# Embedding of a vision tower: token weights sent in sixths, norm rows and positions spread by TensorE

### Which function is being tuned?

```python
# x: [32, 16, 768] patches
h = einsum('bnd,de->bne', x, tok_W) + tok_b + pos_emb        # [32, 16, 192]
h = concatenate([cls_tok, h], axis=1)                        # [32, 17, 192]
def _layernorm(x, eps=1e-5):
    return (x - mean(x)) / sqrt(var(x) + eps)
def layer0_attention(x):                                     # x = _layernorm(h)
    n = _layernorm(x) * ln1_g + ln1_b                        # the first norm with weights
    x = x + performer_attention(n)                           # 12 heads, 64 random features
    x2 = _layernorm(x) * ln2_g + ln2_b
    return x + gelu(x2 @ W1 + b1) @ W2 + b2
h = h + layer0_attention(_layernorm(h))
h = h + layer0_moe(_layernorm(h))      # shared expert, 8 experts, top 2
h = h + layer1_attention(_layernorm(h))  # spiking attention
h = h + layer1_moe(_layernorm(h))      # common expert, 8 experts, top 1
```

### Which lines change?

- `keep_warm` at the start has 3 groups of 8 matmuls instead of 11.
- The token weights come in six transfers, each issued just ahead of the patches of the same sixth; one semaphore counts both.
- The five norm rows (960 values) land in one partition. TensorE multiplies a row of ones with them, in three products of 320 columns, which puts them on 119 partitions in PSUM, and ScalarE copies them to `row_sb`.
- Class token, 16 positions and the bias are 18 rows. GpSimd builds a matrix of zeros and ones (`place_of`), and one product for each tile starts the tile's PSUM sum with the right row on each partition.
- The first four sixths are multiplied as before; the last two tile by tile, so the tiles end one after another.
- ScalarE copies each tile from PSUM to `h`; VectorE does statistics and first factors of a tile as it comes.

```diff
@@ -34,7 +34,7 @@
 BLOCKS = [(0, BLK), (BLK, T - BLK)]
 XT_BLOCKS = [(0, BLK), (BLK, TP - BLK)]
 WIDE = T - BLK
-WARM = (11, 1, 7, 6, 11)
+WARM = (11, 1, 7, 6, 3)
 LN_EPS = 1e-5
 FEATURE_EPS = 1e-4
 GW = FC * D
@@ -109,7 +109,7 @@
     return TT if t < NT - 1 else TAIL
 
 
-def tower_kernel(nc, patches, tok_w, tok_b, cls_pos, proj, rows, router_w, router_b, sw, ge,
+def tower_kernel(nc, patches, tok_w, cls_pos, proj, rows, router_w, router_b, sw, ge,
                  a1_main, a1_rem, a1_col, a1_row, moe_b2, out, caps=(160, 128)):
 
     CAP = caps
@@ -204,10 +204,8 @@
         patch_sb = sb("patch_sb", [128, KT, TP])
         tokw_sb = sb("tokw_sb", [128, KT, D])
         patch_end = place[0]
-        tokb_sb = sb("tokb_sb", [TT, D])
-        patch_row = sb("patch_row", [TT, GROUP])
-        is_patch = sb("is_patch", [TT, 1])
-        clspos_sb = sb("clspos_sb", [TT, D])
+        clspos_sb = sb("clspos_sb", [TOKENS + 1, D])
+        place_of = sb("place_of", [TOKENS + 1, TT])
         head_of = sb("head_of", [128, 2, 2 * FEATURES])
         vaug = sb("vaug", [TT, NT, HEADS, 32])
         veps2 = sb("veps2", [TT, 2, NT])
@@ -226,6 +224,8 @@
         ctx_t = sb("ctx_t", [128, HEADS // 4, TP])
         rden = sb("rden", [TT, NT, HEADS])
         top_a = place[0]
+        staged = qkf[0:1, :, :, :].rearrange("p a w n -> p (a w n)")
+        rows_row, ones_row = staged[:, 0:5 * D], staged[:, 5 * D:5 * D + TT]
         place[0] = patch_base
         am = sb("am", [TT, 3, 2, NT, TT])
         assert place[0] <= patch_end
@@ -305,10 +305,10 @@
 
 
         patch_in = [sem(f"patch_in{i}") for i in range(KT)]
-        tok_in = sem("tok_in"); clspos_in = sem("clspos_in"); rows_in = sem("rows_in")
+        clspos_in = sem("clspos_in"); rows_in = sem("rows_in")
         proj_in = sem("proj_in"); router_in = sem("router_in"); b2_in = sem("b2_in")
         w_in = [sem(f"w_in{i}") for i in range(RING)]; a1_in = sem("a1_in"); a1bn_in = sem("a1bn_in")
-        ones_ready = sem("ones_ready"); patch_rows = sem("patch_rows"); const = sem("const"); zeroed = sem("zeroed"); zero_stored = sem("zero_stored")
+        ones_ready = sem("ones_ready"); places_ready = sem("places_ready"); rows_spread = sem("rows_spread"); rows_ready = sem("rows_ready"); h_ready = sem("h_ready"); const = sem("const"); zeroed = sem("zeroed"); zero_stored = sem("zero_stored")
         vec = sem("vec"); pool_step = sem("pool_step")
         embedded = sem("embedded"); var_ready = sem("var_ready"); std_ready = sem("std_ready")
         first_rstd = sem("first_rstd"); summed = sem("summed"); x0_ready = sem("x0_ready"); vaug_ready = sem("vaug_ready")
@@ -355,6 +355,9 @@
             def settle(self):
                 self.eng.wait_ge(self.steps, self.n)
 
+            def after(self, n):
+                self.eng.wait_ge(self.steps, n)
+
         def count_of_rounds(eng, r):
             eng.wait_ge(rounds_ready, r + 1)
             return eng.value_load(rounds[0:1, r:r + 1], min_val=0, max_val=ROUNDS[r] - 1)
@@ -375,8 +378,8 @@
 
         @block.sync
         def _(sp):
-            sp.dma_start(tokw_sb[:, :, :], tok_w).then_inc(tok_in, 16)
             for kt in range(KT):
+                sp.dma_start(tokw_sb[:, kt, :], tok_w[:, kt, :]).then_inc(patch_in[kt], 16)
                 sp.dma_start(patch_sb[:, kt, :], patches[:, kt, :]).then_inc(patch_in[kt], 16)
 
             def weights(n):
@@ -483,9 +486,13 @@
             c = Chain(pool, pool_step)
             g = nc.gpsimd
             g.memset(ones_b[:, :], 1.0).then_inc(ones_ready, 1)
-            c.link(g.memset(patch_row[:, :], 1.0))
-            g.affine_select(out=patch_row[:, :], in_=patch_row[:, :], compare_op=ALU.not_equal, fill=0.0, base=0,
-                            pattern=[[-TOKENS, GROUP]], channel_multiplier=1).then_inc(patch_rows, 1)
+            g.memset(ones_row, 1.0)
+            c.link(g.memset(place_of[:, :], 0.0))
+            places = chunk2(place_of[:, :], TOKENS)
+            c.link(g.affine_select(out=places, in_=places, compare_op=ALU.not_equal, fill=1.0, base=0,
+                                   pattern=[[0, GROUP], [-1, TOKENS]], channel_multiplier=1))
+            g.affine_select(out=places, in_=places, compare_op=ALU.is_ge, fill=1.0, base=32 * TOKENS,
+                            pattern=[[0, GROUP], [-1, TOKENS]], channel_multiplier=-32).then_inc(places_ready, 1)
             g.memset(ident[:, :], 0.0)
             g.memset(bmask[:, :], 1.0)
             g.memset(head_of[:, :, :], 0.0)
@@ -536,7 +543,7 @@
                                        ALU.subtract, ALU.mult)
             last.then_inc(x0_ready, 1)
 
-            def places(r, j, t):
+            def rows_of_slots(r, j, t):
                 return bass.IndirectOffsetOnAxis(ap=slot[0:rows_of(t), r, j, t:t + 1], axis=0)
 
             def dispatch(r):
@@ -545,7 +552,7 @@
                 pool.wait_ge(zero_stored, 64)
                 for j in range(2 - r):
                     for t in range(NT):
-                        g.indirect_dma_start(out=xd[r][:, :], out_offset=places(r, j, t),
+                        g.indirect_dma_start(out=xd[r][:, :], out_offset=rows_of_slots(r, j, t),
                                              in_=xn[0:rows_of(t), t, :], in_offset=None).then_inc(dispatched[r], 16)
 
             def collect(r):
@@ -554,7 +561,7 @@
                 for t in range(NT):
                     for j in range(2 - r):
                         g.indirect_dma_start(out=yg[0:rows_of(t), j, t, :], out_offset=None,
-                                             in_=yd[r][:, :], in_offset=places(r, j, t)).then_inc(collected[r][t], 16)
+                                             in_=yd[r][:, :], in_offset=rows_of_slots(r, j, t)).then_inc(collected[r][t], 16)
 
             dispatch(0)
             pool.wait_ge(bn_inv, 1)
@@ -587,14 +594,30 @@
 
             pe.wait_ge(ones_ready, 1)
             keep_warm(WARM[4], 0, ones_b, TT)
-            pe.wait_ge(tok_in, 16)
-            for kt in range(KT):
-                pe.wait_ge(patch_in[kt], 16)
+            pe.wait_ge(places_ready, 1)
+            pe.wait_ge(rows_in, 16)
+            for i in range(3):
+                last = mm(PS[0:TT, i, 0:5 * D // 3], ones_row, rows_row[:, i * 5 * D // 3:(i + 1) * 5 * D // 3], start=True,
+                          stop=True)
+            last.then_inc(rows_spread, 1)
+            pe.wait_ge(clspos_in, 16)
+            for t in range(NT):
+                mm(PS[0:TT, 3 + t, 0:D], place_of[:, :], clspos_sb[:, :], start=True, stop=False)
+
+            def embed(t, kts):
+                for kt in kts:
+                    last = mm(PS[0:TT, 3 + t, 0:D], patch_sb[:, kt, cols(t)], tokw_sb[:, kt, :], start=False,
+                              stop=kt == KT - 1)
+                return last
+
+            for kt in range(KT - 2):
+                pe.wait_ge(patch_in[kt], 32)
                 for t in range(NT):
-                    last = mm(PS[0:TT, 3 + t, 0:D], patch_sb[:, kt, cols(t)], tokw_sb[:, kt, :], start=kt == 0,
-                              stop=kt == KT - 1)
-                    if kt == KT - 1:
-                        last.then_inc(embedded, 1)
+                    embed(t, (kt,))
+            for kt in (KT - 2, KT - 1):
+                pe.wait_ge(patch_in[kt], 32)
+            for t in range(NT):
+                embed(t, (KT - 2, KT - 1)).then_inc(embedded, 1)
             pe.wait_ge(const, 1)
 
             tiled = [False]
@@ -625,6 +648,7 @@
                 if part:
                     pe.wait_ge(xt_vec, 2 + stage)
 
+            pe.wait_ge(rows_ready, 1)
             keep_warm(WARM[0], 0)
             to_features(0)
             pe.wait_ge(xt_act, 3)
@@ -1092,11 +1116,9 @@
         @block.scalar
         def _(act):
             s = nc.scalar
-            act.dma_start(tokb_sb[:, :], tok_b.partition_broadcast(TT)).then_inc(clspos_in, 16)
+            act.dma_start(rows_row, rows).then_inc(rows_in, 16)
             act.dma_start(clspos_sb[:, :], cls_pos).then_inc(clspos_in, 16)
             act.dma_start(proj_sb[:, :], proj).then_inc(proj_in, 16)
-            act.dma_start(row_sb[:, :, :].rearrange("p a d -> p (a d)"),
-                          rows.rearrange("a d -> (a d)").partition_broadcast(TT)).then_inc(rows_in, 16)
             act.dma_start(rw[:, :, :], router_w[0:D0]).then_inc(router_in, 16)
             act.dma_start(rwr[:, :, :], router_w[D0:D]).then_inc(router_in, 16)
             act.dma_start(rb[:, :], router_b.partition_broadcast(TT)).then_inc(router_in, 16)
@@ -1121,6 +1143,12 @@
             def groups(w):
                 return by_group[:, w, :, :].rearrange("p t (i c) -> p t i c", c=32)[:, :, :, 0:HEADS]
 
+            act.wait_ge(rows_spread, 1)
+            s.activation(row_sb[:, :, :].rearrange("p a d -> p (a d)").rearrange("p (b n) -> p b n", b=3),
+                         PS[0:TT, 0:3, 0:5 * D // 3], ACT.Copy).then_inc(rows_ready, 1)
+            for t in range(NT):
```

(48 more changed lines are left out.)

### What did one profiled run look like?

How to read it: one execution, slowest core, us unless ns; L and a number is a source line. 1 busy time by engine, 2 the same in 40 slices (tenths; PEclk the granted TensorE clock), 3 DMA queues, 4 the chain that set the end, 5 groups by cost and what they waited for, 6 DMA issues and landing times.

```text
span 352.2 us, 6481 instructions
## 1 busy us (share of the span) xinstructions
PE 318.3 (90%) x2704; PEld 269.3 (76%) x2704; DVE 136.0 (39%) x398; ACT 86.1 (24%) x193; POOL 59.0 (17%) x82
## 2 busy tenths in 40 slices
PE   8998988889999999999999999989778899999930
PEld 8986676759865988889988867955776678899920
DVE  0087366943472131252221124666927360311102
ACT  1013541263332011222222123010020730333300
POOL 7419000000027200032000027200000023000023
PEclk9999999999999999999999999999659899999985
DMA  7499999992502451555564442030000002577213
GB/s 223 150 406 373 424 422 414 425 398 86 203 10 63 130 209 36 214 195 208 213 215 150 150 161 66 20 137 0 2 0 0 2 10 73 191 260 273 76 33 85
DMA packets 15730, 59.06 MB, mean 168 GB/s; under 512 B 2970, under 2 KB 8488, under 8 KB 13142
## 3 DMA queue, kind: packets, MB, share of 16 engines
q1 hardware_dynamic: 12784, 54.50, 41.9%
q0 software_dynamic: 1920, 2.53, 2.8%
q10 hardware_dynamic: 998, 1.64, 1.3%
HBM read 38.48 MB, written 20.15 MB: 166 GB/s over the span
## 4 chain that ended last, share of the span: by engine, by line
PE 59%; issue 15%; DVE 11%; POOL 3%; ACT 2%; DMA 1%; POOLq 0%; DVEq 0%
PE PS L772 14%; PE PS L770 14%; PE PS L804 8%; PE PS L577 5%; PE PS L912 4%; PE PS L916 2%; PE PS L1059 2%; POOL xd L548 2%; PE PS L692 2%; PE PS L678 1%; DVE am L1429 1%; PE PS L681 1%; DVE stats L1291 1%; PE PS L711 1%; PE PS L1030 1%
## 5 line engine op out<-in xcount | busy, mean ns | idle before, releaser
L804 PE MATMUL PS<-ring,hid 128*119 128x192 f32 (+2 forms) x336 | 57.9, 329 | 0.0
L804 PEld LDWEIGHTS PS<-ring,hid 128*119 128x119 f32 (+2 forms) x336 | 53.1, 179 | 3.2 <-issue 1.2
L1491 DVE SCALAR_TENSOR_TENSOR hid<-PS,act_out 128x480 f32<-128x480 f32 (+2 forms) x34 | 20.1, 591 | 69.1 <-ACT act_out L1165 69.1
L548 POOL DMA_INDIRECT xd<-xn,slot x15 | 16.7, 1112 | 137.5 <-DVE slot L1571 133.5
L770 PE MATMUL PS<-xg,ring 128*128 128x160 f32 (+2 forms) x288 | 35.7, 293 | 1.4 <-DVE xg L1585 1.4
L1165 ACT ACTIVATE act_out<-PS 128x480 f32<-128x480 f32 (+2 forms) x34 | 17.7, 520 | 72.8 <-PE PS L772 72.7
L770 PEld LDWEIGHTS PS<-xg,ring 128*128 128x128 f32 (+1 forms) x288 | 32.5, 190 | 2.1 <-DVE xg L1585 2.1
L770 PE MATMUL PS<-xt,ring 128*128 128x238 f32 (+3 forms) x144 | 32.8, 406 | 1.3 <-ACT xt L1110 0.9
L1173 ACT ACTIVATE hid<-PS,ring 128x128 f32<-128x128 f32 (+2 forms) x72 | 23.5, 413 | 40.2 <-PE PS L772 40.2
L556 POOL DMA_INDIRECT yg<-yd,slot x15 | 16.7, 1113 | 97.2 <-SPq L464 47.4
L772 PE MATMUL PS<-xt,ring 64*128 64x238 f32 (+3 forms) x144 | 32.6, 432 | 0.0
(11 more groups left out here) (208 smaller groups left out, 397.4 us busy)
## 6 DMA issues: line engine op xcount, KB each, us to landing
ring<-in_sw SPq DMA_DIRECT2D x10, 1728.0 KB, 7.4
ring<-in_ge SPq DMA_DIRECT2D x10, 1155.0 KB, 5.6
xd<-zero_rows SPq DMA_DIRECT2D x1, 4320.0 KB, 44.2
yd<-zero_rows SPq DMA_DIRECT2D x1, 4320.0 KB, 46.2
xd<-zero_rows SPq DMA_DIRECT2D x1, 3840.0 KB, 25.5
yd<-zero_rows SPq DMA_DIRECT2D x1, 3840.0 KB, 34.5
patch_sb<-in_patches SPq DMA_DIRECT2D x6, 297.5 KB, 9.6
xe<-xd SPq DMA_DIRECT2D x8, 120.0 KB, 2.7
```

The costliest lines, as they stand in the source:

```text
L548: g.indirect_dma_start(out=xd[r][:, :], out_offset=places(r, j, t), in_=xn[0:rows_of(t), t, :], in_offset=None).then_inc(dispatched[r], 16)
L804: last = mm(out_ap, hid[:, hb, i, at:at + n], w[:, base + i * D:base + (i + 1) * D], start=start and i == 0, stop=i == FC - 1, skip_group_ ...
L1491: v.scalar_tensor_tensor(out=hid[:, u.index % 2, c_:c_ + u.chunks, 0:width], in0=chunk2(PS[:, UPB[pair], 0:u.chunks * width], width), scal ...
```

### What were the times without the change?

| | |
|---|---|
| time, median of 3 | 356.44 us |
| time of the profiled execution | 353.95 us |
| its span | 352.2 us |
| TensorE matmul busy | 318.3 us (90%) |
| VectorE busy | 136.0 us (39%) |
| ScalarE busy | 86.1 us (24%) |
| chain that ended last: TensorE | 59% |
| the same: issue | 15% |
| the same: VectorE | 11% |

### Did it help?

Run time went up by 1.0%.

The changed kernel takes 359.73 us (358.98 to 361.13), against 356.22 us for the kernel before in the same comparison: a ratio of 1.0101, 95% interval 1.0076 to 1.0126, so 3.6 us slower. The prediction said 355.9 us, in a range of 354.4 to 357.8.

A forecast was written before the change was run, and what follows sets the result against it. TensorE, not the DMA, was taken to bound the embedding. From 356.4 us, 0.4 us came off for the embedding, with a little more if row products bring the clock up sooner: 355.9 us, range 354.4 to 357.8.

The forecast's parts named there:

- the moment at which the clock comes up: TensorE's start: the low level, 1.2 GHz, was read as lasting up to about 6.7 us.
- the positions: Five position products after the rows: 5 x 0.333 = 1.7 us at full pace, ending at 8.5 us.
- the patches: The 30 patch products behind the positions: the same 10 us in any order, embedding ending at 18.5 us.
- The account to the first transpose: Start to first transpose: embedding ends at 18.5 instead of 18.9 us, 0.4 us gained, and the transposes shift with it.
- The rival in the prediction: Late one-partition row transfer idles TensorE, clock stays low: positions 1.7 us more, half a microsecond waiting, 358.2 us; slower 0.26.
- The row products: Three products of 320 columns after the short filling: 1.11 us each at half pace, 3.3 us, to 6.9.
- The first sixth of patches: Before the patch products: should have landed by 8.5 us, since broadcasts of 89 to 446 KB leave the DMA.
- The new order of the last two sixths: Patch products of the embedding: the 30 products take the same 10 us in any order.
- The small gain: Whole kernel: 0.4 us from the embedding, a little more if row products bring the clock up sooner.
- VectorE's chain: Behind the embedding: gets shorter, but the 1.6 us won buy nothing because the filling holds the transposes.
- The chain itself: From the last product to the first normalised tile: about 3.2 us, against 4.85 before.
- The filling behind the embedding: Between embedding and first transpose: the 88 filling matmuls stay, 5.08 us, and now hold the transposes alone.

### Why was the prediction wrong?

**The main cause.** The change put eight products with very few rows where a dense filling matmul had run: three with 1 of TensorE's 128 rows filled, five with 18. While they ran, TensorE was busy without a gap but its clock stayed at the low level, 1.2 GHz of 2.4, until 14.7 us, 4.3 us into the patch products; before the change it had come up at 6.8 us. With zeros in the unused rows, the data moved to the last rows, and number, columns and place of the products kept, the clock came up at 4.7 us and this padded kernel took 355.05 us, ratio 0.9976 to the kernel before, instead of 1.0101. That is 4.4 us for the filled rows, more than the whole 3.6 us that the change had cost.

**The step that failed.** It is the moment at which the clock comes up. The prediction read from the pace of the filling that the low level ends at about 6.7 us, and took that moment over to the changed kernel, as if it hung on TensorE being busy, not on what it was busy with. It priced the positions at the full pace, 1.7 us, and let the patches start at 8.5 us and take 10. They took 3.4 us, started at 10.4 and took 12.1. The account to the first transpose, forecast 0.4 us early and measured 4.1 us late: positions 1.7, patches 2.1, rows 0.15 later, and 0.56 in the filling behind the embedding, together 4.5 us.

**The rival in the prediction.** It had the clock staying low through rows, positions and part of the first sixth, but blamed a late row transfer. No such wait occurred: the row products followed the filling at 3.7 us. It added 1.7 us for the positions and 0.5 for the waiting, and nothing for the patch products, which lost 2.1; so even this rival, at 358.2 us, came out too low. The clock needs no idle stretch to stay down; this was the misreading. The Trainium skill, "TensorE: Matmul & The Clock Gate", section "What's actually happening", says that the gate is set by how busy the array has lately been. By "busy" as the profile counts it the clock should have come up as before; the measurement decides, and it says that 3.35 us of rows and 3.4 us of positions at 100% busy didn't bring it up.

**Could more filling have saved it?** Not the eleven groups of before. With all eleven groups of filling kept ahead of the thin products the clock came up at 6.0 us, the products ran at the full pace, and 1.1 us behind them the granted clock fell to 0.50 for 3.4 us; that kernel took 359.98 us, no better. The same short filling in the kernel before, without any added product, moved the transposes 2.2 us and the time 1.0 us (0.4 to 1.7).

**What was right.** The row products took 3.35 us (forecast 3.3) at the low level. The first sixth of patches had landed in time: no transfer held the first patch product, not even in the padded kernel, where it starts at 7.41 us. The new order of the last two sixths cost nothing: in the padded kernel the patches took 9.91 us, against 9.98 before. The small gain was there once the clock was up: that kernel's first transpose stands at 22.73 us, 1.05 us ahead of the kernel before, and its time is 0.9 us less (0.1 to 1.6), against 0.4 forecast. VectorE's chain did get shorter, and bought nothing: the first normalised tile was there at 25.13 us, and the 88 filling matmuls held the transposes until 27.89. With six of its eleven groups taken away the transposes started at 25.15 us and the kernel took 357.36 us. The chain itself was estimated a little long: from the end of the patch products at 22.49 us to the first tile 2.6 us, forecast 3.2.

**Smaller terms.** The filling behind the embedding took 5.6 us instead of 5.0 from its start to the first transpose. The waits of the changed kernel show why:

```profile
PEld PS L592 <- issue: 0.5, 3, 0.2
```

Three stops of 0.17 us before a group's first weight load came in the last groups of this loop. The padded kernel and the one with eleven groups at the start have them too; the changed kernel with five groups here has none, nor has the kernel before, with the long or the short filling at the start. Where they come from is open.

The spans of the two profiles differ by 5.0 us, more than the 3.6 us of the timed runs. The shift is 4.1 us at the transposes and still 4.0 where the dense layers begin (76.79 against 72.81 us). One further piece stands at the first router, here in the changed kernel's timeline and windows (PE busy and its records stand first):

```profile
100.27 1.93 PE L794 MATMUL PS<-xt,ring 64*128 64x238 f32 x7
102.14 2.49 PE L796 MATMUL PS<-xt,ring 128*128 128x238 f32 x8
```

```profile
100.00:103.40 3.40, 3.40 (x14) 2.66 (x14) 2.40 (x22) 2.09 (x3) 0.00 (x0) 0.50 0.06 24
```

The kernel before, timeline of the same products:

```profile
96.15 1.05 PE L770 MATMUL PS<-xt,ring 64*128 64x238 f32 x7
97.13 1.87 PE L772 MATMUL PS<-xt,ring 128*128 128x238 f32 x8
99.87 0.22 PE L871 MATMUL PS<-maskb,tri 119*119 119x8 bf16 x1 [0.87 <-DVE maskb L1541]
```

The granted clock was 0.50 for 3.4 us there and 1.00 in the kernel before; part of it fell into the 0.87 us that TensorE had waited for `maskb`, and 0.55 us are left. All four experiments' profiles have this fall near 100 us, and in the kernel with padded rows it hits products without slack: sixteen of them took 4.35 us instead of 2.71. The profile before (353.95 us) is quicker than the lowest timed run of that kernel, 354.48 us, and is the only one without it, so this piece belongs to the comparison of two executions, and isn't shown to be an effect of the change. Some 0.4 us of the 5.0 are left unexplained.

### What carries over to other kernels?

A stretch in which TensorE is busy all the time may still leave its clock low: look at how many rows the products fill, and read the pace of records of one shape, not the busy share or the granted clock alone. Where a product of few rows is used to spread or add small data early in a kernel, fill the other rows with zeros if that is cheap (two memsets on idle VectorE and a little more on GpSimd here, 4.4 us won). A long filling ahead of it didn't help here (359.98 us). When a chain is shortened, shorten the filling that was tuned to its length, too: in the padded kernel the first tile is ready at 19.97 us and the filling holds the transposes until 22.73. The two remedies weren't run together.

### What did the runs show of the hardware?

- A thin product is no cheaper than a full one: the ten position records took 1.79 us with 18 rows (clock up) and 1.79 us with 128 rows. The Trainium skill, "TensorE: Matmul & The Clock Gate", section "Why this matters for your kernels", says the same of a single product of 32 rows, and the trace agrees.
- The granted clock fell behind products that fill few rows while TensorE shows 100% busy: in the changed kernel with eleven groups it was 0.50 from 12.8 to 16.2 us, during full products, after 3.4 us of rows and positions; in the kernel before, with the same filling and no such products, it didn't fall there.
- The start-up level isn't in the granted clock column: it reads 1.00 while 32-bit records of 192 columns start 0.320 us apart instead of 0.163. The trace's clock record begins with the rise.
- The moment at which the clock comes up differs between executions with the same start: 6.8 us in the kernel before and 6.0 us in the changed kernel with eleven groups, the same 88 matmuls from 1.1 us on. In the kernel before with the short filling it came 5.1 us after the patch products began, in the changed kernel 4.3 us after.
